# Layer 1's attention: maxima by pairs of banks, epsilons on GpSimd, query rows on ScalarE

**Profiler page.** One profiled execution on the slowest core, in us unless ns is written; L12 is line 12 of the kernel. 1 busy time (PEld: TensorE's weight loads), 2 busy tenths in 40 slices (PEclk: granted clock), 3 DMA queues, 4 the chain that ended last, 5 costly groups with the idle time before them and its releaser, 6 DMA issues. The chain is left out here.

```text
span 876.6 us, 15244 instructions
## 1 busy us (share of the span) xinstructions
PE 792.9 (90%) x5224; PEld 563.8 (64%) x5224; DVE 560.5 (64%) x1299; ACT 382.9 (44%) x847; POOL 239.3 (27%) x296
## 2 busy tenths in 40 slices
PE   5888888999999999998778889999988979999996
PEld 2445454788898999994335555555655437888884
DVE  3788974743332222223787999999996356888864
ACT  1445544333321111110224766676675326777760
POOL 2434330250000000004632433544332311333330
PEclk8999989999999999999789999999999888999999
DMA  9344551283179999845710001110134139999817
GB/s 342 161 184 177 240 194 37 71 304 149 37 279 354 384 367 321 307 153 146 197 49 1 25 8 45 37 40 28 52 115 162 55 124 347 376 363 383 293 52 252
DMA packets 57104, 158.01 MB, mean 180 GB/s; under 512 B 7181, under 2 KB 36749, under 8 KB 51709
## 3 DMA queue, kind: packets, MB, share of 16 engines
q1 hardware_dynamic: 51700, 141.97, 45.2%
q0 software_dynamic: 5328, 15.08, 4.8%
HBM read 114.21 MB, written 42.81 MB: 179 GB/s over the span
## 5 line engine op out<-in xcount | busy, mean ns | idle before, releaser
L1267 PEld LDWEIGHTS ps<-f_xT,f_rg 128*128 128x128 f32 x920 | 113.4, 192 | 5.5 <-DMA f_rg<-w_routed 2.0
L1267 PE MATMUL ps<-f_xT,f_rg 128*128 128x128 f32 x920 | 113.9, 275 | 1.6 <-DMA f_rg<-w_routed 1.6
L1172 DVE TENSOR_TENSOR f_rhT<-f_gate,ps 128x256 f32<-128x256 f32 (+1 forms) x69 | 25.9, 376 | 117.5 <-ACT f_gate L977 77.8
L2074 ACT ACTIVATE b_PX<-ps 128x512 f32<-128x512 f32 x128 | 72.7, 597 | 44.9 <-PE ps L2309 43.3
L1807 DVE TENSOR_REDUCE b_smax<-ps 128x4 f32<-128x1024 f32 x64 | 77.8, 1215 | 11.9 <-PE ps L2285 11.6
L977 ACT ACTIVATE f_gate<-ps 128x256 f32<-128x256 f32 (+1 forms) x69 | 24.1, 349 | 134.5 <-PE ps L1267 134.5
L2602 POOL DMA_INDIRECT y<-f_ys,f_to x47 | 45.1, 959 | 93.4 <-DVE f_to L2680 88.1
L1281 PE MATMUL ps<-f_rd,f_rhT 128*128 128x256 f32 x230 | 62.3, 387 | 0.0
L2309 PE MATMUL ps<-b_Q,b_Cx 100*128 100x256 f32 x256 | 55.3, 323 | 6.1 <-ACT b_PX L2074 5.8
L2309 PEld LDWEIGHTS ps<-b_Q,b_Cx 100*128 100x128 f32 x256 | 41.1, 203 | 26.2 <-ACT b_PX L2074 11.5
L1579 POOL MEMSET b_half<- 128x1 f32 x1 | 0.1, 99 | 211.3 <-POOLq L68 211.3
(11 more groups left out here) (333 smaller groups left out, 1876.0 us busy)
## 6 DMA issues: line engine op xcount, KB each, us to landing
f_rg<-w_routed SPq DMA_DIRECT2D x23, 1280.0 KB, 8.0
rows<-a_blank SPq DMA_DIRECT2D x16, 1152.0 KB, 7.1
f_rd<-w_routed SPq DMA_DIRECT2D x23, 640.0 KB, 4.9
f_rw<-w_ffn SPq DMA_DIRECT2D x19, 704.0 KB, 5.9
rw<-w_ffn SPq DMA_DIRECT2D x16, 704.0 KB, 5.7
later<-w_ffn SPq DMA_DIRECT2D x12, 704.0 KB, 6.3
f_xs<-rows SPq DMA_DIRECT2D x31, 144.0 KB, 5.2
f_yk<-y SPq DMA_DIRECT2D x8, 512.0 KB, 7.9
```

The costliest lines, as they stand in the source:

```text
L1267: mm = nc.tensor.matmul(ps[:, u % 4, k * P:(k + 1) * P], rg[b % R_SLOTS][:, off:off + P], xT[b % 2][:, c, :], start=(c == 0), stop=(c == C ...
L2074: nc.scalar.activation(PX[g % RING][:].rearrange("p c m -> p (c m)"), ps[:, RETS + G_TURN[g] % 2, :], ACT.Exp, scale=XSC).then_inc(turn_re ...
```

**Old kernel.**

| | before |
|---|---|
| device time, median of 3 runs | 879.19 us (878.84 to 879.92) |
| the profiled execution's own time | 878.84 us |
| its span | 876.6 us |
| TensorE matmul, busy | 792.9 us (90%) |
| VectorE, busy | 560.5 us (64%) |
| ScalarE, busy | 382.9 us (44%) |
| GpSimd, busy | 239.3 us (27%) |

**Reference program.**

```python
def _layernorm(x, axis=-1, eps=1e-05):
    m = jnp.mean(x, axis=axis, keepdims=True)
    v = jnp.var(x, axis=axis, keepdims=True)
    return (x - m) / jnp.sqrt(v + eps)
...
        b, s, _ = x.shape
        q = (x @ Wq).reshape(b, s, N_HEADS, HEAD_DIM).transpose(0, 2, 1, 3)
        k = (x @ Wk).reshape(b, s, N_KV, HEAD_DIM).transpose(0, 2, 1, 3)
        v = (x @ Wv).reshape(b, s, N_KV, HEAD_DIM).transpose(0, 2, 1, 3)
...
        q1, q2 = (q[..., :SUB], q[..., SUB:])
        k1, k2 = (k[..., :SUB], k[..., SUB:])
        a1 = jnp.einsum('bhqd,bhkd->bhqk', q1, k1) * scale
        a2 = jnp.einsum('bhqd,bhkd->bhqk', q2, k2) * scale
...
        p1 = jax.nn.softmax(a1.astype(jnp.float32), axis=-1).astype(x.dtype)
        p2 = jax.nn.softmax(a2.astype(jnp.float32), axis=-1).astype(x.dtype)
        diff = jax.nn.relu(p1 - lam[None, :, None, None] * p2)
        diff = diff / (diff.sum(axis=-1, keepdims=True) + 1e-06)
        out = jnp.einsum('bhqk,bhkd->bhqd', diff, v)
        out = out.transpose(0, 2, 1, 3).reshape(b, s, N_HEADS * HEAD_DIM)
        return out @ Wo
...
    x = x + _L0_attn_ref(_layernorm(x, axis=-1), L0_attn_Wq, L0_attn_Wk, L0_attn_Wv, L0_attn_Wo)
    x = x + _L0_xattn_ref(_layernorm(x, axis=-1), ctx_2048, mask_BxS2_bk0)
    x = x + _L0_ffn_ref(_layernorm(x, axis=-1), ...)
    x = x + _L1_attn_ref(_layernorm(x, axis=-1), L1_attn_Wq, L1_attn_Wk, L1_attn_Wv, L1_attn_Wo, L1_attn_lam)
    x = x + _L1_xattn_ref(_layernorm(x, axis=-1), ctx_2048, ctx_2048)
    x = x + _L1_ffn_ref(_layernorm(x, axis=-1), ...)
    return x
```

**Patch.** The maxima and the subtraction of two units are now one instruction each over two neighbouring banks, so that the units lie in banks 0, 1 and then 1, 2; the exponentials wait for all four units. On VectorE the choice of experts moves behind the first pair, and the cross-attention's maxima number 7 stand between the pairs. The epsilon of the variances is added by GpSimd. The small term of the divisor, 1e-6 of the sum, is formed by GpSimd and added by VectorE. The query rows of the cross-attention are normalised by ScalarE, with a scale and a bias, instead of by VectorE. Tile 1's first transposes use bank 0 in place of bank 1, with other waits.

```diff
--- before.py
+++ after.py
@@ -1426,9 +1426,10 @@
         qT = slots("qT", [P, JP, 2, SEQ])
         Kbd = slots("Kbd", [P, BLK, SEQ])
         Vbd = slots("Vbd", [P, B2, 2, 2 * HD])
-        mx = slots("mx", [P, UNITS * BLK])
+        mx = slots("mx", [P, UNITS, BLK])
         e = slots("e", [P, UNITS, KV, 2, SEQ])
         esum = slots("esum", [P, UNITS, KV, 2])
+        least = slots("least", [P, UNITS, KV])
         w = slots("w", [P, UNITS, KV])
         d = slots("d", [P, UNITS, KV, SEQ])
         dsum = slots("dsum", [P, UNITS * KV])
@@ -1477,6 +1478,7 @@
         k_placed = sem("k_placed")
         scored = sem("scored")
         shifted = sem("shifted")
+        least_ready = sem("least_ready")
         exp_ready = sem("exp_ready")
         w_ready = sem("w_ready")
         diff_ready = sem("diff_ready")
@@ -1595,9 +1597,8 @@
                     return
                 n = 2 if k == 2 else t % 2
                 pool.wait_ge(var_ready[k], t + 1)
-                if k == 1:
-                    nc.gpsimd.tensor_tensor(rstd[n][:], veps[n][:], half[:], ALU.pow).then_inc(rstd_ready[k], 1)
-                    return
+                step.done(nc.gpsimd.tensor_scalar(veps[n][:], mv[n][:, 1:2], EPS, None, ALU.add))
+                step.wait()
                 step.done(nc.gpsimd.tensor_tensor(rstd[n][:], veps[n][:], half[:], ALU.pow))
                 step.wait()
                 nc.gpsimd.tensor_scalar(shift_by[n][:], mv[n][:, 0:1], rstd[n][:], -1.0, ALU.mult, ALU.mult).then_inc(rstd_ready[k], 1)
@@ -1619,6 +1620,7 @@
                 wb = bc(w[s][:, u].rearrange("p u g -> p (u g)"), 2, SEQ)
                 step.done(nc.gpsimd.tensor_tensor(e4[:, :, 1], e4[:, :, 1], wb, ALU.mult))
                 step.wait()
+                nc.gpsimd.tensor_scalar(least[s][:, u], esum[s][:, u, :, 0], 1e-6, None, ALU.mult).then_inc(least_ready, 1)
                 nc.gpsimd.tensor_tensor(d[s][:, u].rearrange("p u g k -> p (u g) k"), e4[:, :, 0], e4[:, :, 1],
                                         ALU.subtract).then_inc(diff_ready, 1)
 
@@ -1705,9 +1707,7 @@
             def normalise(x, n, k):
                 step.done(nc.vector.bn_stats(stats[n][:], x))
                 step.wait()
-                step.done(nc.vector.bn_aggr(mv[n][:], stats[n][:]))
-                step.wait()
-                nc.vector.tensor_scalar(veps[n][:], mv[n][:, 1:2], EPS, None, ALU.add).then_inc(var_ready[k], 1)
+                nc.vector.bn_aggr(mv[n][:], stats[n][:]).then_inc(var_ready[k], 1)
 
             def take(t):
 
@@ -1735,17 +1735,18 @@
                 nc.vector.tensor_tensor(Kbd[t % 2][:], bc(ps[:, 1, 0:SEQ], 1, BLK), bc(K[:, K_B8:K_B8 + BLK], 2, SEQ),
                                         ALU.mult).then_inc(k_placed, 1)
 
-            def shift(t, k):
-                if t is None:
-                    return
-                s, u = t % 2, k % B2 * JP + k // B2
-                dve.wait_ge(scored, t * UNITS + k + 1)
-                sc = ps[:, k % 3, :].rearrange("p (h k) -> p h k", k=SEQ)
-                m = mx[s][:, u * BLK:(u + 1) * BLK]
+            def shift(t, j):
+
+                if t is None:
+                    return
+                s = t % 2
+                dve.wait_ge(scored, t * UNITS + (j + 1) * B2)
+                sc = ps[:, j:j + B2, :].rearrange("p b (h k) -> p b h k", k=SEQ)
+                m = mx[s][:, j::JP]
                 step.done(nc.vector.tensor_reduce(m, sc, AX, ALU.max))
                 step.wait()
-                eu = e[s][:, u].rearrange("p g h k -> p (g h) k")
-                nc.vector.tensor_tensor(eu, sc, bc(m, 2, SEQ), ALU.subtract).then_inc(shifted, 1)
+                nc.vector.tensor_tensor(e[s][:, j::JP].rearrange("p u g h k -> p u (g h) k"), sc, bc(m, 3, SEQ), ALU.subtract
+                                        ).then_inc(shifted, 1)
 
             def weights(t, b):
 
@@ -1772,8 +1773,8 @@
                 step.done(nc.vector.tensor_reduce(ds, d[s][:, b * JP:(b + 1) * JP].rearrange("p u g k -> p (u g) k"), AX, ALU.add))
                 step.wait()
                 ds3 = ds.rearrange("p (u g) -> p u g", u=JP)
-                step.done(nc.vector.scalar_tensor_tensor(out=ds3, in0=esum[s][:, b * JP:(b + 1) * JP, :, 0], scalar=1e-6, in1=ds3,
-                                                         op0=ALU.mult, op1=ALU.add))
+                dve.wait_ge(least_ready, t * B2 + b + 1)
+                step.done(nc.vector.tensor_tensor(ds3, least[s][:, b * JP:(b + 1) * JP], ds3, ALU.add))
                 step.wait()
                 nc.vector.reciprocal(ds, ds).then_inc(dsum_ready, 1)
 
@@ -1784,13 +1785,6 @@
                 nc.vector.tensor_tensor(X[:, t, :], ps[:, 1, 0:D], X[:, t, :], ALU.add).then_inc(x_added, 1)
                 dve.wait_ge(x_added, t + 1)
                 normalise(X[:, t, :], t % 2, 1)
-
-            def query_rows(t):
-                if t is None:
-                    return
-                s = t % 2
-                dve.wait_ge(rstd_ready[1], t + 1)
-                nc.vector.tensor_scalar(xq[:], X[:, t, :], mv[s][:, 0:1], rstd[s][:], ALU.subtract, ALU.mult).then_inc(xn_ready[1], 1)
 
             def query_low(t):
                 if t is None:
@@ -1937,7 +1931,6 @@
                 add_attention(a_)
                 maxima(b_, 4)
                 rope(front(e_))
-                query_rows(a_)
                 maxima(b_, 5)
                 take_logits(c_)
                 query_low(a_)
@@ -1946,12 +1939,10 @@
                     add_rows(1)
                     take(1)
                 maxima(b_, 6)
+                shift(e_, 0)
                 choose(c_)
-                shift(e_, 0)
+                maxima(b_, 7)
                 shift(e_, 1)
-                maxima(b_, 7)
-                shift(e_, 2)
-                shift(e_, 3)
                 if e_ == 0:
                     rope(1)
                 weights(e_, 0)
@@ -1982,7 +1973,7 @@
                 if t is None:
                     return
                 act.wait_ge(xn_turned[k], t + 1)
-                to, bank = (xT[t % 2], int(t == 1)) if k == 0 else (cT, OUT)
+                to, bank = (xT[t % 2], 0) if k == 0 else (cT, OUT)
                 nc.scalar.copy(to[:], ps[:, bank, 0:D].rearrange("p (c t) -> p c t", c=C)).then_inc(xT_ready[k], 1)
 
             def place_v(t):
@@ -2006,7 +1997,7 @@
             def exps(t, b):
                 if t is None:
                     return
-                act.wait_ge(shifted, t * UNITS + b + 3)
+                act.wait_ge(shifted, (t + 1) * JP)
                 eb = e[t % 2][:, b * JP:(b + 1) * JP].rearrange("p u g h k -> p (u g h k)")
                 nc.scalar.activation(eb, eb, ACT.Exp, scale=SC).then_inc(exp_ready, 1)
 
@@ -2048,6 +2039,8 @@
             def query_high(t):
                 if t is None:
                     return
+                act.wait_ge(rstd_ready[1], t + 1)
+                nc.scalar.activation(xq[:], X[:, t, :], ACT.Identity, bias=shift_by[t % 2][:], scale=rstd[t % 2][:]).then_inc(xn_ready[1], 1)
                 act.wait_ge(xn_ready[1], t + 1)
                 nc.scalar.copy(xq_hi[:], xq[:]).then_inc(xq_high, 1)
 
@@ -2141,12 +2134,12 @@
                     return
                 pe.wait_ge(xn_ready[k], t + 1)
                 if k == 0 and t == 1:
-                    pe.wait_ge(shifted, 2)
+                    pe.wait_ge(shifted, 1)
                 elif k == 0:
                     pe.wait_ge(pT_ready[1], t)
                 else:
                     pe.wait_ge(read_cross, t + 1)
-                of, bank = (xn[t % 2], int(t == 1)) if k == 0 else (row[t % 2], OUT)
+                of, bank = (xn[t % 2], 0) if k == 0 else (row[t % 2], OUT)
                 for c in range(C):
                     mm = nc.tensor.transpose(ps[:, bank, c * P:(c + 1) * P], of[:, c * P:(c + 1) * P], ident)
                 mm.then_inc(xn_turned[k], 1)
@@ -2156,14 +2149,14 @@
                     return
                 s = t % 2
                 pe.wait_ge(xT_ready[0], t + 1)
+                if t == 1:
+                    pe.wait_ge(shifted, JP)
                 if t > 1:
                     pe.wait_ge(x_added, t)
                 for c in range(C):
                     mm = nc.tensor.matmul(ps[:, 1, 0:320], xT[s][:, c, :], W[:, c, W_QK:W_QK + 320],
                                           start=(c == 0), stop=(c == C - 1))
                 mm.then_inc(qk_ready, 1)
-                if t == 1:
-                    pe.wait_ge(shifted, 3)
                 if t > 1:
                     pe.wait_ge(aT_ready, t)
                 for b in range(B2):
@@ -2182,7 +2175,7 @@
                 s = t % 2
                 pe.wait_ge(rope_ready, t + 1)
                 if t == 1:
-                    pe.wait_ge(shifted, UNITS)
+                    pe.wait_ge(shifted, JP)
                 for n in range(2 * JP):
                     for b in range(B2):
                         rows = slice(b * SEQ, (b + 1) * SEQ)
@@ -2208,14 +2201,14 @@
```

(6 more changed lines are left out.)

**Estimate beforehand.** VectorE was taken to bound the kernel, TensorE close behind. Savings less new waits gave -0.2 to +0.4 us per tile, near +1 us over eight tiles; query copy and first tiles added +1 to 2: 881.5 us, range 874 to 887.

**Outcome.** The kernel now needs 2.1% more time.

The changed kernel takes 897.69 us (median of 11 runs, 893.94 to 904.13) against 879.29 us for the kernel before (median of 12): ratio 1.0214, 95% interval 1.0185 to 1.0242. It is slower by some 18 us. The profiled execution took 897.13 us, its span is 895.3 us.

The account below looks back on a forecast made before the run.

Parts of the forecast that it names:

- slower as the likeliest side: Whole kernel: slower by over 0.2% had chance 0.44, faster by over 0.2% 0.32, within 0.2% 0.24.
- the wait that costs most: Before the sums of exponentials: the first exponential no longer starts after three of four units, leaving 1.06 us open.
- A second wait, ahead of the maxima: First pair's scores: VectorE already waits 0.40 us, and the expert choice, some 0.6 us, no longer fills that wait.
- VectorE sets the pace: Layer 1's attention, steady part: VectorE busy 23.45 of about 24.5 us per tile, TensorE close behind at 21.90.
- The sums start about 1.3 us later: Sums of exponentials after the placed keys: start about 1.3 us later than before, in spite of the pairs.
- that stall: Second pair's masks wait for the whole first subtraction, stalling TensorE about 0.9 us.
- Against 0.9 to 1.5 us of remaining savings: Per tile: late sums set against VectorE's remaining savings of 0.9 to 1.5 us, leaving -0.2 to +0.4 us.
- may fall to about 200 ns: Divisor's two sums on VectorE: mean falls from 465 ns to about 200 if not held up, saving 0 to 0.6 us.
- +1 to 2 us more: Late query copy stalling TensorE, and first tiles, a chain of latencies, gaining some tenths: together +1 to 2 us.
- The path by TensorE: ScalarE's spread query copy comes later and stalls TensorE; counted within the +1 to 2 us more.

**Why the prediction was wrong.**

The prediction gave 881.5 us with a range of 874 to 887; 897.7 was measured. It had slower as the likeliest side and named the wait that costs most, but it set savings against it that were not there, and the loss came out some eight times as large (18.4 us for 2.3).

**Main cause: the first exponential starts late.** A tile's scores come in four units. With maxima and subtractions by pairs of units, ScalarE's first exponential waits for all four units of scores instead of three, and VectorE stands idle 1.12 us in each round before the sums of the exponentials; before, that idle time was nought. On the kernel before, that one wait, changed alone, gives 895.4 us against 879.4, and the five rounds from tile 2 to tile 7 grow from 151.3 to 160.6 us; in the changed kernel they are 161.3. Put back within the changed kernel (second pair as two single units) it gives back 6.5 of the 18.4 us, and 9.1 of 16.6 us where the pairs are the whole change. The parts do not add up: the pairs alone cost 16.6 us, the rest of the change alone 7.3, both together 18.4. So the late exponential is the largest single cause and is enough by itself for most of the loss, but undoing it leaves the changed kernel 12 us slower than before.

**A second wait, ahead of the maxima.** The first pair can only start when two units of scores are there, and the expert choice no longer stands ahead of it. VectorE's waits for the self-attention's scores, ahead of the maxima, rise from 1.9 to 5.9 us over the five rounds. The prediction named this wait and gave it no price of its own. With the pairs alone and the second one split, where the exponential is in time again, 5.6 us of this wait are left, and the five rounds are 2.6 us longer than before. Whether the wide first pair or the new order causes it was not separated.

**VectorE sets the pace: half right, with a wrong length.** The prediction took 24.5 us for one tile. That was the length of a window of the trace, not a period; from one tile's rotary product to the next a round is 30.3 us. The share of VectorE was read rightly (29.2 of 30.3 us busy), and a gap of 1.12 us on it did lengthen the round by 1.3. But work taken from it did not shorten the round, as the savings below show.

**"The sums start about 1.3 us later": right, and a little small.** From the placed keys to the sums it took 8.9 us (535.8 to 544.7) and takes 10.5 (580.9 to 591.4), 1.6 more. With the pairs alone a round grew by just that, from 30.3 to 31.9 us. TensorE's masks for the second pair must wait for the whole first subtraction; that stall was given as 0.9 us and is 0.56:

```profile
586.11 0.59 PE L2207 MATMUL ps<-b_causal,b_idb 128*128 128x512 bf16 x2 [0.56 <-DVE b_e L1748]
```

**"Against 0.9 to 1.5 us of remaining savings": this is the step that failed.** The prediction set against the late sums what epsilons, query rows and the divisor's additions would save on VectorE, so that -0.2 to +0.4 us per tile were left. On the kernel before with the pairs alone a round takes 31.9 us, and with epsilons, query rows and divisor on top 32.2: they save nothing and add 0.3. Epsilons on GpSimd and query rows on ScalarE, without the rest, shorten a round by 0.15 us and leave the kernel at 879.2. VectorE has 0.6 us less work per round there and waits 0.6 us more for TensorE, 0.36 us ahead of a cross maximum that the query rows had filled, and 0.20 ahead of the attention's sum: what stood before these two operands was not on VectorE alone. The trace of before showed TensorE nearly as full, 27.3 of 30.3 us; the prediction said that TensorE was close behind and did not use it. A saving in front of an operand that another engine delivers is capped by the time at which it arrives.

**Two sums of the divisor "may fall to about 200 ns": wrong, with the sign turned.** The prediction had kept open that the plain addition could be held up as the fused one is (0 to 0.6 us of saving), but not that it could be held longer. The mean of 465 ns that it read was of two kinds: one addition of 0.74 us in most rounds and one of 0.17, which had nothing to give. The plain addition takes 504 ns on average; without the pairs it is 1.05 us against 0.74 for the first one. It has 8 elements and ends with GpSimd's subtraction of 512 elements that runs beside it, and the extra term on GpSimd moves that subtraction 0.3 us later. A product of 8 elements grows with it, from 0.17 to 0.32 us. With the term on GpSimd the kernel without the pairs takes 886.7 us, without it 879.2; within the whole change the term is worth 2.3 us. The Trainium skill, page "SBUF — State Buffer", section "Who interferes with whom", states that a VectorE instruction with two SBUF inputs contends with a GpSimd instruction that reads SBUF, and the later one waits until the earlier ends. The trace agrees: without the pairs, VectorE's addition ends at 552.68 us, GpSimd's subtraction, begun 0.24 us before it, at 552.66.

**The first tiles and the query copy, "+1 to 2 us more": too small.** The fill of the pipeline (from tile 0's rotary product to tile 2's) grew from 58.5 to 61.9 us and the drain (from tile 7's to the end) from 80.2 to 81.9, together 5.1 us. With the epsilons and query rows alone the fill was 58.1 us, in all the others 61.9 to 67.8. This varies more than the steady rounds do, and how it divides among the parts was not settled.

**The path by TensorE: a wrong turn.** The prediction added a cost because ScalarE's copy of the spread query rows comes later and stalls TensorE. The stall is there, 1.64 us for 0.64. With that copy moved ahead of the exponential the stall vanished, and the kernel took 899.9 us: no gain.

In sum for the profiled runs, 18.7 us more of span are 10.0 in the five rounds, 3.4 in the fill and 1.7 in the drain. The pipeline starts 4.8 us later (413.6 us before and 418.4 after), and what follows the drain is 1.2 us shorter. That start was anywhere from 409 to 418 us in the ten traces, nearly all of it code that is the same, so this part says nothing of the change.

**What to carry to other kernels.**

Two instructions made one save little when each is long (0.15 us of 1.37 for the maxima here) and delay everything that could start after the first of them (1.6 us from keys to sums here); look at which engine works under the second half before merging. A saving on the busiest engine counts only from the next operand that another engine delivers, so check for each one what else the next instruction waits for. And a small two-input VectorE instruction beside a long GpSimd one can be priced by the GpSimd one (1.05 us for 8 elements here): handing GpSimd a little more work can lengthen it.

**What the runs showed of the hardware.**

The granted clock of TensorE fell to 0.90 in some rounds once the exponential came late. In the five rounds it was 1.00 or 0.94 before. It was 1.00 in all five with the pairs alone and the second one split, and again with the epsilons, divisor and query rows alone; with the late exponential alone it was 0.90 in two of five rounds (a mean over the round of the full 2.4 GHz and the lower level of 1.2), and those took 32.7 to 32.9 us instead of 31.6 to 31.8:

```profile
605.21:638.10 32.89, 29.73 (x241) 18.41 (x237) 29.11 (x63) 19.83 (x41) 13.76 (x16) 0.90 0.11 35
```

So a gap of 1.12 us went with a round 2.4 us longer than before there, which is part of why that one wait cost 16 us. TensorE waited 1.97 us at a stretch for the query copy, where it had waited 0.64, but it did so in all five rounds, those at 0.95 too; and the clock was also 0.90 in two rounds of the kernel in which the query copy came first and this wait was gone. So what sets it off is open.

The holding of a small VectorE instruction follows where it starts. The same fused addition of 8 elements took 0.48 to 0.74 us in the five rounds of before, and 0.26 to 0.74 with the late exponential alone. Begun 1.01 us after GpSimd's subtraction of 1.28 us it took 0.29, begun 0.57 us after it 0.74, each ending 0.02 to 0.03 us behind that subtraction.
